# Linear attention between two binary FFNs on 8 cores: Q two slots behind K and V, phiQ kept in an SBUF ring

**Profiler page.** One profiled execution on the slowest core, in us unless ns is written; L12 is line 12 of the kernel. 1 busy time (PEld: TensorE's weight loads), 2 busy tenths in 40 slices (PEclk: granted clock), 3 DMA queues, 4 the chain that ended last, 5 costly groups with the idle time before them and its releaser, 6 DMA issues.

```text
span 1540.8 us, 25120 instructions; the slowest of 8 cores (1529.4 to 1540.8 us)
## 1 busy us (share of the span) xinstructions
PE 1429.1 (93%) x7680; PEld 625.6 (41%) x7680; DVE 1086.6 (71%) x1690; ACT 482.2 (31%) x969; POOL 169.8 (11%) x295
## 2 busy tenths in 40 slices
PE   0597889999999999999999999999999998999988
PEld 0143334434444444444444444444444443433333
DVE  1474557767877777777777777777777655877776
ACT  2021223343332333333323332333333332333320
POOL 0011221111110110111101110111011100000000
PEclk9799989999999999999999999999999999999999
DMA  9779887656656555776566555666565432455434
GB/s 246 156 182 154 158 176 194 165 139 154 160 148 167 160 152 141 171 161 161 140 161 164 153 151 156 161 161 148 159 160 144 134 93 83 126 134 131 112 114 137
DMA packets 256063, 233.64 MB, mean 152 GB/s; under 512 B 209536, under 2 KB 209536, under 8 KB 255936
## 3 DMA queue, kind: packets, MB, share of 16 engines
q1 hardware_dynamic: 222336, 121.67, 35.9%
q0 software_dynamic: 33600, 110.39, 23.6%
HBM read 106.17 MB, written 83.89 MB: 123 GB/s over the span
## 4 chain that ended last, share of the span: by engine, by line
PE 75%; DMA 10%; DVE 7%; issue 3%; ACT 3%; SPq 2%; DVEq 0%; ACTq 0%; POOLq 0%
PE pB L450 25%; PE pC L450 24%; PE pA L537 12%; PE pA L450 11%; DMA xt<-x 7%; DMA u0fm<-u 2%; PE pB L467 2%; SPq L173 2%; DVE st L249 1%; DVE st L250 1%; PE pKV L506 1%; DVE u L345 1%; ACT rd L382 1%; ACT rd L384 1%; DVE kb L312 0%
## 5 line engine op out<-in xcount | busy, mean ns | idle before, releaser
L377 ACT ACTIVATE ln<-mv,epsc 128x1 f32<-128x1 f32 x192 | 56.5, 295 | 735.3 <-DVE mv L253 735.1
L450 PE MATMUL pA<-sw,u0fm 128*128 128x512 bf16 x1008 | 245.4, 391 | 38.0 <-DMA u0fm<-u 30.3
L450 PE MATMUL pB<-wqo,attnfm 128*128 128x512 bf16 x1024 | 240.9, 390 | 14.0 <-DVE attnfm L264 14.0
L537 PE MATMUL pA<-u1q,wqo 128*128 128x512 bf16 x1024 | 234.8, 379 | 0.3 <-issue 0.3
L450 PE MATMUL pC<-sw,u2fm 128*128 128x512 bf16 x1024 | 231.5, 379 | 3.3 <-DVE yt L364 3.3
L450 PE MATMUL pB<-wk,u1fm 128*128 128x512 bf16 x1024 | 233.2, 381 | 1.0
L450 PE MATMUL pC<-wv,u1fm 128*128 128x512 bf16 x1024 | 231.5, 379 | 1.7 <-ACT rd L382 1.7
L450 PEld LDWEIGHTS pA<-sw,u0fm 128*128 128x128 bf16 x1008 | 96.4, 100 | 175.0 <-issue 75.0
L450 PEld LDWEIGHTS pB<-wqo,attnfm 128*128 128x128 bf16 x1024 | 102.0, 100 | 143.3 <-issue 29.4
L450 PEld LDWEIGHTS pC<-sw,u2fm 128*128 128x128 bf16 x1024 | 100.0, 98 | 124.7 <-issue 4.3
L450 PEld LDWEIGHTS pC<-wv,u1fm 128*128 128x128 bf16 x1024 | 100.0, 98 | 123.3 <-issue 3.1
(11 more groups left out here) (65 smaller groups left out, 1426.6 us busy)
## 6 DMA issues: line engine op xcount, KB each, us to landing
xt<-x SPq DMA_DIRECT2D x64, 512.0 KB, 5.8
y1scr<-xt POOLq DMA_DIRECT2D x64, 512.0 KB, 2.9
yt<-y1scr POOLq DMA_DIRECT2D x64, 512.0 KB, 4.6
out<-yt SPq DMA_DIRECT2D x64, 512.0 KB, 2.9
u1scr<-u1fm POOLq DMA_DIRECT2D x64, 256.0 KB, 2.4
u1q<-u1scr POOLq DMA_DIRECT2D x64, 256.0 KB, 3.5
wqo<-wfT SPq DMA_DIRECT2D x8, 512.0 KB, 11.4
wk<-wkT POOLq DMA_DIRECT2D x1, 2048.0 KB, 21.3
```

What stands on the lines that cost most here:

```text
L377: e.activation(tmp, var, AF.Ln, bias=epsc[:, :]).then_inc(sC, 1)
L450: mm = e.matmul(dst, lhs(c), w_sb[:, c, h * 512:(h + 1) * 512], start=(c == 0), stop=(c == 7))
L537: mm = e.matmul(pA[:, k, :], wq[:, kc, c * P:(c + 1) * P], u1q[:, g % 2, :, kc, :], start=(kc == 0), stop=(kc == 7))
```

**Old kernel.**

| | before |
|---|---|
| median of 3 runs | 1547.84 us |
| lowest of them | 1543.71 us |
| the profiled execution: its time | 1542.31 us |
| its span, slowest core | 1540.8 us |
| spans of the eight cores | 1529.4 to 1540.8 us |
| mean granted clock of the cores | 0.981 to 0.988 |
| TensorE busy | 1429.1 us (93%) |
| VectorE busy | 1086.6 us (71%) |
| ScalarE busy | 482.2 us (31%) |
| moved by DMA | 233.64 MB |

**Reference program.**

```python
x = x + 0.5 * ffn(layernorm(x))        # ffn(u) = u @ sign(W).T
x = x + attention(layernorm(x))
x = x + 0.5 * ffn(layernorm(x))

def attention(x):                      # x: 32 x 2048 x 1024, 16 heads of 64
    Q, K = phi(x @ Wq.T + bq), phi(x @ Wk.T + bk)      # phi(x) = elu(x) + 1
    V = x @ Wv.T + bv
    KV  = einsum('bhnd,bhne->bhde', K, V)              # sum over the whole sequence
    out = einsum('bhnd,bhde->bhne', Q, KV)
    norm = einsum('bhnd,bhd->bhn', Q, K.sum(axis=2))[..., None] + 1e-6
    return (out / norm) @ Wo.T + bo
```

**Patch.** Q runs two slots behind K and V (LQ 16 to 2) and reads the u1fm tiles in SBUF, which are now kept as two groups of four; the copy of u1 in DRAM is gone. phiQ is written into a ring `att` of six groups in SBUF, where N reads it 15 slots later and the attention overwrites it in place. In the last slots (n >= NEND = 49) N writes pA and pKV instead of pB and pC. The normalisation u2 moves from VectorE to ScalarE. To make room, xt and yt share one buffer `xy` of seven tiles (xt had five, yt four), and u0, u0fm and u1 have one buffer where they had two. The leads change: F two slots ahead of K (was three), the x statistics one more slot (was two), A four slots behind N (was three). wq is loaded in slots -1 and 0 (was 3 to 10), wo in slots 8 to 15; the first staging of the FFN weight uses `att`.

```diff
-NX = 5
-NY = 4
-NU = 4
-LF = 3
-LX = LF + 2
-LQ = NJ
-LN = LQ + 1
-LA = LN + 3
+NX = 4
+NY = 3
+NXY = NX + NY
+NA = 6
+LF = 2
+LX = LF + 1
+LQ = 2
+LN = NJ + 1
+LA = LN + 4
 LO = LA + 2
+NEND = NT + LQ - LN
...
# GpSimd (queue 0)
-                    e.dma_start(out=y1scr[f], in_=xt[:, f % NX, :]).then_inc(dY1o[f % NX], 16)
-                    e.wait_ge(dU1T[f % NU], 16 * (f // NU + 1))
-                    e.dma_start(out=u1scr[f], in_=u1fm[:, f % NU, :, :]...).then_inc(dU1o[f % NU], 16)
-                if 3 <= i < 11:
-                    c = i - 3
-                    e.dma_start(out=wq[:, c, :], in_=wqT[c * P:(c + 1) * P, :]).then_inc(gWq, 16)
+                    e.dma_start(out=y1scr[f], in_=xy[:, f % NX, :]).then_inc(dY1o[f % NX], 16)
+                if -1 <= i < 1:
+                    for c in range(4 * (i + 1), 4 * (i + 2)):
+                        e.dma_start(out=wq[:, c, :], in_=wqT[c * P:(c + 1) * P, :]).then_inc(gWq, 16)
+                if 8 <= i < 16:
+                    c = i - 8
...
-                r = i - LQ + 4
-                if 0 <= r < NT:
-                    if r >= 8:
-                        e.wait_ge(tQ, 8 * (r // 4 - 1))
-                    e.wait_ge(dU1o[r % NU], 16 * (r // NU + 1))
-                    e.dma_start(out=u1q[:, (r // 4) % 2, r % 4, :, :]..., in_=u1scr[r]).then_inc(dQi[r % 8], 16)
...
# VectorE
         def phi_q(v, q, k):
+            dst = att[:, (q // 4) % NA, c, :]
-            vsync(v, v.tensor_scalar(eq[:, k, :], eq[:, k, :], 1.0, None, ALU.min))
-            v.scalar_tensor_tensor(phiQ[:, (2 * q + k) % 4, :], pA[:, k, :], bq1[:, c:c + 1],
-                                   eq[:, k, :], ALU.add, ALU.max).then_inc(vQ, 1)
+            vsync(v, v.tensor_scalar(dst, dst, 1.0, None, ALU.min))
+            v.scalar_tensor_tensor(dst, pA[:, k, :], bq1[:, c:c + 1], dst, ALU.add, ALU.max).then_inc(vQ, 1)
...
-                if hasN and hasF:
+                if hasN and not hasQ or hasN and hasF:
                     v.wait_ge(tN, 2 * n + 2)
                     mult_attn(v, n, 0)
...
                 if 0 <= t < NT:
-                    v.wait_ge(sR3, t + 1)
-                    v.tensor_scalar(u2[:, :], yt[:, t % NY, :], mv3[:, t % 2, 0:1], rs3[:, t % 2, :],
-                                    ALU.subtract, ALU.mult).then_inc(vU2, 1)
+                    v.tensor_scalar(nm3[:, t % 2, :], mv3[:, t % 2, 0:1], -1.0, None, ALU.mult).then_inc(vNm, 1)
...
# ScalarE
-                if hasN and hasF:
+                if hasN and not hasQ or hasN and hasF:
                     rdens(n)
...
                     rstd(e, mv3[:, t % 2, 1:2], ln3[:, t % 2, :], rs3[:, t % 2, :], sR3)
+                    e.activation(nm3[:, t % 2, :], nm3[:, t % 2, :], AF.Identity, scale=rs3[:, t % 2, :]).then_inc(sC, 1)
+                    e.activation(u2[:, :], xy[:, ybuf(t), :], AF.Identity, bias=nm3[:, t % 2, :],
+                                 scale=rs3[:, t % 2, :]).then_inc(sU2, 1)
...
# TensorE
+                X, Y = (pB, pC) if n < NEND else (pA, pKV)     # where N writes
+                if hasN and not hasQ:
+                    den_num(i, 2 * NT)                         # N first in a slot without Q
...
-                            mm = e.matmul(pA[:, k, :], wq[:, kc, c * P:(c + 1) * P], u1q[:, g % 2, :, kc, :],
+                            mm = e.matmul(pA[:, k, :], wq[:, kc, c * P:(c + 1) * P], u1fm[:, g % 2, :, kc, :],
```

More of the change, by code:

```diff
@@ L22, with ybuf, yuse @@
 ATT_EPS = 1e-6
-NX = 5
-NY = 4
-NU = 4
-LF = 3
-LX = LF + 2
-LQ = NJ
-LN = LQ + 1
-LA = LN + 3
+NX = 4
[7 more added lines that the diff above has]
+LA = LN + 4
 LO = LA + 2
+YALL = NT - 19
+NEND = NT + LQ - LN
 HEADS = ((0, 2), (3, 1))
+def ybuf(t):
+    return NX + t % NY if t < YALL else (t - YALL) % NXY
+def yuse(t):
+    return sum(ybuf(j) == ybuf(t) for j in range(t + 1))
 def upto(n):
@@ L66, in build_nc @@
         wv = sb("wv", [P, 8, D], BF16)
[L67 to L76, removed]
+        wq = sb("wq", [P, 8, D], BF16)
+        wo = sb("wo", [P, 8, D], BF16)
+        xy = sb("xy", [P, NXY, D], F32)
+        u0 = sb("u0", [P, D], BF16)
+        u0fm = sb("u0fm", [P, 8, P], BF16)
+        u1 = sb("u1", [P, D], BF16)
+        u1fm = sb("u1fm", [P, 2, 4, 8, P], BF16)
         kb = sb("kb", [P, D], BF16)
@@ L108, in build_nc @@
         rs3 = sb("rs3", [P, 2, 1], F32)
+        nm3 = sb("nm3", [P, 2, 1], F32)
         pA = es.enter_context(nc.psum_tensor("pA", [P, 2, 512], F32))
@@ L121, in build_nc @@
         dX = [sem(f"dX{b}") for b in range(NX)]
-        dU0T = [sem(f"dU0T{b}") for b in range(2)]
-        dU1T = [sem(f"dU1T{b}") for b in range(NU)]
+        dU0T = sem("dU0T")
+        dU1T = [sem(f"dU1T{b}") for b in range(8)]
         dU2T = [sem(f"dU2T{b}") for b in range(2)]
         dY1o = [sem(f"dY1o{b}") for b in range(NX)]
[L126 to L129, removed]
+        dY1i = [sem(f"dY1i{b}") for b in range(NXY)]
+        dOut = [sem(f"dOut{b}") for b in range(NXY)]
         vC, vBk, vMv1, vU0, vY1, vMv2, vU1 = [sem(n) for n in ("vC", "vBk", "vMv1", "vU0", "vY1", "vMv2", "vU1")]
         vBz, vKvz, vKb, vPhiK, vQ, vAt = [sem(n) for n in ("vBz", "vKvz", "vKb", "vPhiK", "vQ", "vAt")]
-        vYb, vY2, vMv3, vU2, vY3 = [sem(n) for n in ("vYb", "vY2", "vMv3", "vU2", "vY3")]
-        sC, sR1, sR2, sR3, sEK, sV, sEQ, sLd, sRd = [
-            sem(n) for n in ("sC", "sR1", "sR2", "sR3", "sEK", "sV", "sEQ", "sLd", "sRd")]
+        vYb, vY2, vMv3, vNm, vY3 = [sem(n) for n in ("vYb", "vY2", "vMv3", "vNm", "vY3")]
+        sC, sR1, sR2, sR3, sEK, sV, sEQ, sLd, sRd, sU2 = [
+            sem(n) for n in ("sC", "sR1", "sR2", "sR3", "sEK", "sV", "sEQ", "sLd", "sRd", "sU2")]
         tF, tKV, tK, tV, tN, tQ, tA, tF2 = [sem(n) for n in ("tF", "tKV", "tK", "tV", "tN", "tQ", "tA", "tF2")]
@@ L148, in _ @@
             load_x(0)
[L149 to L152, removed]
+            for c in range(8):
                 load_wf(c)
[L154 to L158, removed]
+                if c in (1, 4, 6):
+                    load_x((1, 4, 6).index(c) + 1)
             for i in SLOTS:
@@ L162, in _ @@
                     e.wait_ge(vU1, f + 1)
[L163 to L167, removed]
+                    if f >= 8:
+                        e.wait_ge(tQ, 8 * (f // 4 - 1))
+                    e.dma_start(out=u1fm[:, (f // 4) % 2, f % 4, :, :], in_=u1[:, :],
+                                transpose=True).then_inc(dU1T[f % 8], 16)
                 a = i + LX
@@ L170, in _ @@
                     e.wait_ge(vU0, a + 1)
[L171 to L178, removed]
+                    if a >= 1:
+                        e.wait_ge(tF, a)
+                    e.dma_start(out=u0fm[:, :, :], in_=u0[:, :], transpose=True).then_inc(dU0T, 16)
+                if NX <= a + 2 < NT:
+                    e.wait_ge(vU1, a + 3 - NX)
+                    e.wait_ge(dY1o[(a + 2) % NX], 16 * ((a + 2) // NX))
+                    load_x(a + 2)
                 o = i - LO
@@ L190, in _ @@
             e.wait_ge(vY3, NT)
-            for b in range(NY):
-                e.wait_ge(dOut[b], 16 * len(range(b, NT, NY)))
+            for b in range(NXY):
+                e.wait_ge(dOut[b], 16 * sum(ybuf(t) == b for t in range(NT)))
         @block.gpsimd
@@ L262, in mult_attn, with phi_k @@
+        def phi_k(v, i):
+            v.wait_ge(sEK, i + 1)
+            vsync(v, v.tensor_scalar(ek[:, :], ek[:, :], 1.0, None, ALU.min))
+            v.tensor_tensor(ek[:, :], ek[:, :], kb[:, :], ALU.max).then_inc(vPhiK, 1)
         def mult_attn(v, n, k):
+            num = (pB, pC)[k] if n < NEND else (pA, pKV)[k]
             v.wait_ge(sRd, 2 * n + k + 1)
-            v.tensor_tensor(attnfm[:, (n // 4) % 2, 2 * (n % 4) + k, :], (pB, pC)[k][:, 1, :], rd[:, k, :],
+            v.tensor_tensor(att[:, (n // 4) % NA, 2 * (n % 4) + k, :], num[:, 1, :], rd[:, k, :],
@@ L265, in mult_attn, with kv_state @@
                             ALU.mult).then_inc(vAt, 1)
+        def kv_state(v, s):
+            v.wait_ge(tKV, NJ * (s + 1))
+            if s == 0:
+                v.wait_ge(gBias, 48)
+            if s >= 1:
+                v.wait_ge(tN, 2 * NJ * s)
+                v.wait_ge(vAt, 2 * NJ * s)
+            for b in range(2):
+                c4 = slice(4 * b, 4 * b + 4)
+                zb = pKv[:, b, :, HD:HD + 1].broadcast_to([P, 4, HD])
+                v.tensor_tensor(bz[:, c4, :], bvb[:, c4, :], zb, ALU.mult).then_inc(vBz, 1)
+                v.tensor_copy(zrep[:, c4, :], zb)
+                v.wait_ge(vBz, 2 * s + b + 1)
+                kv = v.tensor_tensor(kvz[:, c4, :], pKv[:, b, :, 0:HD], bz[:, c4, :], ALU.add)
+            kv.then_inc(vKvz, 1)
@@ L267, in _, with norm0 @@
         @block.vector
         def _(v):
+            def norm0(a):
+                v.wait_ge(sR1, a + 1)
+                if a >= 1:
+                    v.wait_ge(dU0T, 16 * a)
+                v.tensor_scalar(u0[:, :], xy[:, a % NX, :], mv1[:, a % 2, 0:1], rs1[:, a % 2, :],
```

(133 more changed lines are left out.)

66 lines of the change are left out of this document (32 added, 34 removed).

**Outcome.** Slower: a run takes 1.3% more time than it did.

| | before | after |
|---|---|---|
| median | 1545.93 us (4 runs) | 1566.58 us (4 runs) |
| lowest | 1543.71 us | 1563.89 us |
| ratio of after to before, 95% interval | | 1.0133 [1.0093, 1.0172] |
| the profiled execution: its time | 1542.31 us | 1569.18 us |
| its span, slowest core | 1540.8 us | 1567.6 us |

The account below looks back on a forecast made before the run. The prediction took TensorE to bound the kernel, so only head and tail could change: 1547.8 us, less 20 in the head, plus 11 in the tail, about 1538 us, range 1512 to 1564.

Parts of the forecast that it names:

- The steady stretch is bound by TensorE and can't gain: Steady stretch: TensorE has no idle worth naming, so moving Q cannot shorten it; only head and tail can change.
- The tail is a loop of 9.7 us against 8 us of matmuls and loses 25 us: Tail slots: an in-order ScalarE and VectorE loop outlasts the matmuls; fifteen slots lose about 1.6 us each, 25 us.
- the term for the variance and u2: Tail loop: two small variance steps and u2 take about 1.8 us, going by the exponential over 1024 columns.
- The wait for the attention tile goes, 14 us: Tail: the 14.0 us wait goes since the output projection comes one slot later; tail 25 - 14 = 11 us worse.
- The tail shrinks from four projections to two: Tail: each slot goes from four projections to two, leaving 32 matmuls, 7.2 us, about 8 with small attention products.
- The head gains 20 us: Head: net gain about 20 us, after less waiting for later tiles and new waiting for wq.
- the 30.3 us of waits for later u0 tiles: Head: most should go, as slots get four projections where they had three and the u1 copy to DRAM stops competing.
- wq has to arrive early and costs 15 to 25 us of waiting: Head: wq, 4 MB in DRAM, must arrive before slot 2, with 15 to 25 us of new waiting expected.

**Why the prediction was wrong.**

The forecast was 1538 us, somewhat faster, with a range up to 1564. It came to 1566.58 us, 1.3% slower than before and just outside.

**The main cause of the outcome is the normalisation u2 on ScalarE.** In the last slots, which have two projections and no Q, it lies in a loop of ScalarE and VectorE that is longer than the matmuls. With u2 put back on VectorE, all else of the change kept, the kernel took 1531.74 us: 34.8 us less than with the change, and 0.8% less than before it (ratio 0.9920 [0.9894, 0.9946]). The rest of the change is thus a gain. The forecast knew of this loop and counted 25 us for it; what it had the wrong way round is the head (below). The slot of the tail lasted 10.13 us with u2 on ScalarE and 8.41 us without. Two pieces of the way from the statistics to the first Ln of the attention went: the small product for the bias (0.29 us) and u2 (1.24 us), with the semaphores between.

Point by point:

- *The steady stretch is bound by TensorE and can't gain.* Right. Between 330 and 1230 us the waits of TensorE sum to 8.2 us in the changed kernel, against 1.2 before.
- *The tail is a loop of 9.7 us against 8 us of matmuls and loses 25 us.* The mechanism was right, the size was off in two places. The loop took 10.13 us: 9.34 of operations, where 9.0 had been added up, and 0.79 of hand-overs, where 0.7 had been. Most of the 0.34 is in the term for the variance and u2, 1.8 us in the forecast and 2.02 measured, with u2 at 1.24 us and not the 1.15 of an exponential over as many columns. The Trainium skill, "ScalarE: Activation LUTs", section "What ACT_TABLE_LOAD costs", gives 280 ns plus 0.833 ns per element with one operand per partition and 93 ns for each further one; u2 has two, which makes an estimate of 1226 ns, and the trace agrees with 1240. And the matmuls of such a slot are shorter than the 8 us of the forecast: in the run with u2 on VectorE the last slots, which have no attention products, follow each other every 6.91 us; in the others the slot of 8.41 us less its pause of 0.79 leaves 7.6 us, which is the floor. Fifteen slots at 10.13 - 7.6 = 2.5 us make 38 us, not 25. The granted clock is no part of it: it was 0.92 to 1.00 on the eight cores between 1380 and 1500 us, and the slot took 10.13 us on each.
- *The wait for the attention tile goes, 14 us.* Right: 14.0 to 0.4 us. On balance the tail waits rose from 20.8 to 40.9 us, 20 where I had 11.
- *The tail shrinks from four projections to two.* A slip: it had three (Q, output, second FFN), and no term of the sum hung on it.
- *The head gains 20 us.* **This is the step that failed.** Most of the 30.3 us of waits for later u0 tiles was to go, since a fourth projection fills the idle time and the copy of u1 leaves the queues. Those waits rose to 56.4 us, and all of TensorE's waits within the first 330 us rose from 84 to 91 us. The forecast gain is there after 140 us (21.4 to 4.8 us). Before 140 us the waits for later u0 tiles went from 19.4 to 51.6 us. I had passed over what the change does to the order of the head: one u0fm where there were two, x statistics one slot ahead of F where it was two, and the transpose of u0 queued behind that of u1. That made F, y1, statistics, u1 and two transposes into one serial turn of 23 to 27 us, with transposes of 15.2, 9.6 and 9.0 us in it where weights were loading; the fourth F begins at 107.7 us, where the kernel before had it at 72.3. With the u0 transpose put first in the early slots the kernel took 1552.53 us, 14.0 less, and the waits fell from 51.6 to 34.3 us. A second buffer for u0fm on top of it gave nothing (1550.81 us).
- *wq has to arrive early and costs 15 to 25 us of waiting.* The size was about right, by another path. No row shows TensorE waiting for wq; its load makes the third and the fourth u0 transpose longer. With wq copied from wk inside SBUF by GpSimd they took 3.3 and 3.4 us instead of 9.6 and 9.0, which is 12 us on the serial turn. The waits for later u0 tiles fell by only 6.7 us (51.6 to 44.9) and the time was 1564.69 us in one run, because in that run an add of VectorE on the same turn took 7.4 us instead of 0.7 beside the copies. What the kernel would gain without this load is thus not shown; 12 us is my estimate from the transposes.

Why does it come out above before, then, if the traffic fell by 33.6 MB? Because the traffic wasn't on the path where it was saved: TensorE set the steady stretch with it and without it. Putting the bias add of the tail ahead of the attention multiply, a change of order in 15 slots, was alone worth 21.6 us (1544.93 us), and with the head's order too 37.6 us (1528.98 us, ratio to before 0.9903 [0.9882, 0.9925]).

The Trainium skill, "Perfetto Trace Analysis", section "Optimizing Scalar/DVE Operations", says that work may be moved from DVE to Scalar when DVE is saturated. VectorE was busy for 71% here and ScalarE for 31%, so the condition wasn't met. The runs agree so far as they go: with u2 back on VectorE, the fuller of the two, the kernel was faster. What decided here was the loop in the tail and not how full an engine was.

Open: fifteen slots at 1.72 us are 26 of the 34.8 us that u2's return gave. The rest lies ahead of the tail. In the profiled executions the last first-FFN starts at 1275.1 us with the change and at 1269.3 with u2 on VectorE (medians of the eight cores; core 0 alone has 1285 and 1273). 3.1 of these 5.8 us are there by the 25th first-FFN, and what part of them is u2 I can't say. In the steady stretch the waits of TensorE fell from 8.2 to 2.6 us. Open too is why the first two u0 transposes take 24.9 and 15.2 us, where the median over the kernel is 3.3. For the third and the fourth it is the load of wq, shown by the run without it. For the second it is likely the load of wv, right behind which it lands on every core, with wq loaded or not; no run took wk and wv away.

**What to carry to other kernels.**

When a pipeline is rearranged, the steady stretch is not the only one to cost: list the slots in which one stage is missing, and in each add up the loop through every in-order engine as well as the work of the fullest. An operation that moves to the emptier engine can lengthen such a loop, and an operation that needs nothing from it, as the bias add here, can be put into the pause. One buffer where there were two, and one queue that carries two stages, cost next to nothing here while a slot lasted 22 us and made a serial chain while the pipeline filled. What helped there was the order in the queue; a second buffer on top of it didn't, with the transposes still beside the weight loads. And an experiment that takes a load away by a copy puts work on other engines: look in its trace at what the copy slowed before its time is read.

**What the runs showed of the hardware.**

- A DMA transpose of 128x1024 bf16 took 3.3 us from issue to landing in the median. It took 24.9 us at the start, where the loads of the FFN weight and of wk were under way, 15.2 us at 46 us beside the load of wv, and 9.6 and 9.0 us beside the load of wq, against 3.3 and 3.4 without that load. Issued earlier, at 37 us, it took 21.3 us and landed 3 us before wv; at 72 us, beside wq, 22.3 us.
- The tail slots had the same period, 10.13 us, at a granted clock of 0.92 and of 1.00. In these slots TensorE has a pause of 1.7 and one of 0.7 us; four cores of the same execution had 0.94, one 0.92 and three 0.99 or 1.00, so these pauses alone don't say whether the clock falls. With pauses of 0.4 and 0.7 us in 8.81 us, and with one of 0.8 in 8.41, all eight cores had 1.00. 16 matmuls took 5.30 us in some slots of a core at 0.94, and 3.61 us in the others. A clock of 1.00 is 2.4 GHz throughout, and the 0.94 is a mean over the two levels, with stays at 1.2 GHz.
- While GpSimd copied eight tiles of 128x1024 bf16 in SBUF (7.9 us), an add of a constant on VectorE over 128x1024 f32 in SBUF took 7.4 us, on every core; without the copies it took 0.67 us.
